# Gather offsets stored as 16-bit numbers, two to a register load

## The chip, the cores and the metric

The kernel runs on one core of a Trainium2 chip. The metric is device time in microseconds for the whole program, from start to end; lower is better. Five engines work beside each other, each with an instruction stream of its own: PE (TensorE, matrix products), ACT (ScalarE), DVE (VectorE), POOL (GpSimd) and SP (SyncE, which here issues the transfers). They wait for each other only through semaphores. Each stream also carries instructions that the engine's sequencer does alone: loads of registers from memory, register arithmetic, waits.

## The reference

Eight images of 256 channels, 64 by 64 pixels, pass two layers, each added to its input after a group norm. Layer 0 is a linear attention with 5x5 depthwise convolutions. Layer 1, which the change touches, is a sparse attention plus a linear one, with 4 heads of 64 channels and the 4096 pixels taken as 64 blocks of 64 tokens:

```python
q, k, v = split(einsum('oc,bcl->bol', qkv_w, gn(x)))    # 4 heads, 64 blocks, 64 tokens, 64 channels
blk_scores = einsum('bhnd,bhmd->bhnm', q.mean(tokens), k.mean(tokens))
_, lut = top_k(blk_scores, 6)                           # 6 key blocks for each query block
kg, vg = k[lut], v[lut]
o_s = softmax(q @ kg.T / 8) @ vg                        # over 6 * 64 keys
o_l = linear attention of q over the other 58 blocks
out = out_w @ (o_s + o_l @ proj_lw.T + proj_lb)
```

## The kernel before

All is float32. For each image (8 of them, two in each turn of a hardware loop of four) layer 0 is worked off in two halves, and then layer 1 head by head. For each head there is a token stage (L750 to L764: q, k, v of 16 pairs of token tiles, turned and stored), then the **pair loop**, then the linear attention and the turning of the outputs (L829 to L875).

Keys and values of all 64 blocks lie side by side in the tile KVB, 129 columns to a block (KVW = 64 of k, 64 of v, a one), in the lower 64 partitions and again in the upper 64. The pair loop takes 32 pairs (NP) of query blocks. For each pair 2 x 6 key blocks must be gathered from KVB into one of four buffers G (GD = 4): for either block of the pair three into the lower partitions and three into the upper. A gather is an on-chip copy whose source column is read from a register:

- POOL copies the first three of either block to the lower half: 6 copies a pair (L539 to L548).
- ACT copies the fourth to the upper half: 2 copies (L1045 to L1054).
- DVE copies the fifth and sixth: 4 copies (L1304 to L1313).

The 6 offsets of a block (its index times 129, at most LAST = 63 x 129 = 8127) are computed by L1245 as int32 numbers, 8 to a block, and moved by a transfer (L403) into one row, IDXR. From there each engine loads its registers, once a pair, with one register load (L540, L1046, L1305). `pair_offsets` gives the 16 words of a pair. `snap` then fixes a register's value as an operand; it compiles to a move. Together with the multiplication by 4 and the addition of the tile's base it stands in one fused register instruction in front of each copy (L545, L1052, L1311).

The order of a pair is written out by hand. On PE (L821): scores of pair p (L793, waits for all three gathers), the probabilities of pair p-1 turned (L804), their product with the values of pair p-2 (L815), which frees a buffer G for pair p+2. DVE takes the maxima of the scores (L1317), ACT their exp (L1060) and the copy of the turned probabilities (the helper at L951). ACT and DVE gather two pairs ahead (LEAD): DVE loads offsets, takes the maxima, gathers (L1352 to L1357); ACT copies probabilities, loads offsets, does exp, gathers (L1081 to L1089). POOL does nothing but gather, and may be up to four pairs ahead:

```python
for p in range(NP):
    pool.load(pool_regs, pair_offsets(hl, p)[:, :, 0:3])
    if p >= GD:
        pool.wait_ge(s_o, hd * NP + (p - GD + 1))
        settle(pool)
```

Of the kernel before, what the change touches and what calls it, by code (L numbers as in the profile page):

```python
# [17 lines left out]

F32 = mybir.dt.float32
I32 = mybir.dt.int32  # L20
U32 = mybir.dt.uint32
ALU = mybir.AluOpType
# [3 lines left out]
P = 128  # L26
# [8 lines left out]
NH, D = 4, 64  # L35
NBLK = L // D
TOPK = 6
D1 = D + 1
KVW = D + D1
NP = NBLK // 2  # L40
QUADS = NP // 4
GD = 4
LEAD = 2
# [52 lines left out]
def build(nc, x, w0, taps, wp, w1, wo, lw, lb, consts, out, n_batch):  # L96
    with ExitStack() as ctx:
# [24 lines left out]
        class Region:  # L122
# [3 lines left out]
            def take(self, n):  # L126
# [43 lines left out]
        l1 = Region(arena, ARENA)  # L170
        KVB = l1.take(NBLK * KVW)
# [10 lines left out]
        IDXR = ROW[0:1, :].bitcast(I32)  # L182
        gathered = l1.take(GD * 6 * KVW)
        G = [gathered[:, k * 6 * KVW:(k + 1) * 6 * KVW].rearrange("p (b i n) -> p b i n", b=2, i=3)
             for k in range(GD)]
# [8 lines left out]
        COMP = l1.take(NH * NBLK)[0:D, :]  # L194
        IUF = l1.take(8 * NH)
        IDXF = l1.take(8 * NH)[0:D, :]
        IDX = l1.take(8 * NH)[0:D, :].bitcast(I32)
        IU = IUF[0:D, :].bitcast(U32)

        def chunk_of(tile, c):  # L200
# [58 lines left out]
        s_idx = sem("block_indices")  # L259
        s_ir = [sem(f"indices_in_row{i}") for i in range(2)]  # L260
# [43 lines left out]
            for e in range(2):  # L304
                eng.wait_ge(s_free[e], b * IT + 2 + count(i, e))

        def pair_offsets(hl, p):

            at = hl * 8 * NBLK + 16 * p
            return IDXR[:, at:at + 16].rearrange("o (b k) -> o b k", b=2)  # L310

        def wait_filled(eng, b, i):

# [2 lines left out]
        LAST = (NBLK - 1) * KVW  # L316
# [8 lines left out]
        def _(sp):  # L325
# [11 lines left out]
            with sp.Fori(0, n_batch // 2) as pair:  # L337
                for half in range(2):
                    b = sp.snap(2 * pair + half)
# [44 lines left out]
                    for h in range(NH):  # L384
                        hd, hl = b * NH + h, h % 2

                        def q_to_upper(q):
                            if q < 2:
                                sp.wait_ge(s_tbe, hd * TP + 2 * q + 2)
                            else:  # L390
                                sp.wait_ge(s_s, hd * NP + 4 * (q - 1))
                            sp.dma_start(QU[:, q % 2 * CH:(q % 2 + 1) * CH], QO[hl][0:D, q * CH:(q + 1) * CH]
                                         ).then_inc(s_qu[q % 2], 16)

                        def turn_kv(blocks):
                            for m in blocks:
                                if m % 8 == 0:
                                    sp.wait_ge(s_kvd, hd * 8 + m // 8 + 1)
                                sp.dma_start(KVM[m:m + 1, :, :], KVD[:, m, :]).then_inc(s_rel[m % 8], 16)

                        if h >= 2:
                            sp.wait_ge(s_o, hd * NP - NP)
                        sp.dma_start(IDXR[:, hl * 8 * NBLK:(hl + 1) * 8 * NBLK].rearrange("o (n k) -> o n k", k=8),  # L403
                                     IDX[:, 8 * h:8 * h + 8]).then_inc(s_ir[hl], 16)

                        def k_to_upper(j):
                            sp.wait_ge(s_tbe, hd * TP + 2 * j + 2)
                            sp.dma_start(kvb[D:P, 8 * j:8 * j + 8, 0:D],
                                         kvb[0:D, 8 * j:8 * j + 8, 0:D]).then_inc(s_kd[j % 2], 16)

                        for gr in range(4):
                            sp.wait_ge(s_raw, hd * TP + 4 * (gr + 1))
                            v = VN[gr % 2].rearrange("p (t n) -> p t n", t=8)[:, :, 0:D]
                            blocks = kvb.rearrange("p (t u) n -> p t u n", u=2)[:, 8 * gr:8 * gr + 8]
                            for u in range(2):
                                for side in range(2):
                                    sp.dma_start(blocks[D * side:D * (side + 1), :, u, D:2 * D],
                                                 v[D * u:D * (u + 1)]).then_inc(s_vd[gr % 2], 16)
                            for j in range(max(0, 2 * gr - 2), 2 * gr if gr < 3 else 8):
                                k_to_upper(j)  # L420
                        q_to_upper(0)
                        q_to_upper(1)
                        for q in range(2, QUADS):
                            turn_kv(range(16 * (q - 2), min(16 * (q - 1), NBLK)))
                            q_to_upper(q)
# [23 lines left out]
        @block.gpsimd  # L449
        def _(pool):  # L450
            pool.wait_ge(s_bias, 2)
            pool_regs = [pool.alloc_register(f"offset{j}") for j in range(6)]

            def clear_halo(j):

# [8 lines left out]
            with pool.Fori(0, n_batch // 2) as pair:  # L464
                for half in range(2):
                    b = pool.snap(2 * pair + half)
# [50 lines left out]
                    for hp in range(2):  # L517
                        for h in (2 * hp, 2 * hp + 1):
                            hd, hl = b * NH + h, h % 2
# [17 lines left out]
                            pool.wait_ge(s_ir[hl], (b * 2 + hp + 1) * 16)  # L537
                            settle(pool)
                            for p in range(NP):  # L539
                                pool.load(pool_regs, pair_offsets(hl, p)[:, :, 0:3])  # L540
                                if p >= GD:
                                    pool.wait_ge(s_o, hd * NP + (p - GD + 1))
                                    settle(pool)
                                for j in range(6):
                                    off = pool.snap(pool_regs[j], min_val=0, max_val=LAST)  # L545
                                    last = pool.tensor_copy(G[p % GD][0:D, j // 3, j % 3, :],  # L546
                                                            KVB[0:D, bass.ds(off, KVW)])
                                last.then_inc(s_gp, 1)  # L548
                        for k in range(8):
                            i = 2 * k  # L550
# [398 lines left out]
        def _(act):  # L949
            def copy(o, i):  # L950
                return nc.scalar.activation(o, i, ACT.Copy)  # L951
# [16 lines left out]
            with act.Fori(0, n_batch // 2) as pair:  # L968
                for half in range(2):
# [44 lines left out]
                    for hp in range(2):  # L1014
                        act.wait_ge(s_xp, b * XADDS + 16 + 8 * hp)
                        settle(act)
                        for h in (2 * hp, 2 * hp + 1):
# [25 lines left out]
                                store_turned(p)  # L1043

                            def load_offsets(p):  # L1045
                                act.load(act_regs, pair_offsets(hl, p)[:, :, 3:4])  # L1046

                            def gather(p):
                                if p >= GD:
                                    act.wait_ge(s_o, hd * NP + (p - GD + 1))  # L1050
                                for blk in range(2):
                                    off = act.snap(act_regs[blk], min_val=0, max_val=LAST)  # L1052
                                    last = copy(G[p % GD][D:P, blk, 0, :], KVB[D:P, bass.ds(off, KVW)])
                                last.then_inc(s_ga, 1)  # L1054

                            def exp(p):
# [19 lines left out]
                            act.wait_ge(s_ir[hl], (b * 2 + hp + 1) * 16)  # L1076
                            settle(act)
                            for p in range(LEAD):
                                load_offsets(p)
                                gather(p)  # L1080
                            for p in range(NP + 1):  # L1081
                                if p >= 1:
                                    store_probs(p - 1)
                                if p + LEAD < NP:
                                    load_offsets(p + LEAD)
                                if p < NP:
                                    exp(p)
                                if p + LEAD < NP:
                                    gather(p + LEAD)  # L1089
                            for r in range(4):  # L1090
                                act.wait_ge(s_cq, hd * 5 + r + 1)
                                copy(KVQ[:, :, 16 * r:16 * r + 8],
# [12 lines left out]
        def _(dve):  # L1105
            def copy(o, i):
                return nc.vector.tensor_copy(o, i)  # L1107
# [4 lines left out]
            dve.wait_ge(s_wo, 2)  # L1112
            nc.vector.tensor_copy(BIAS, PS[:, 2:4, 0]).then_inc(s_bias, 1)
            dve.sem_inc(s_free[1], 2)
            dve_regs = [dve.alloc_register(f"offset{k}") for k in range(4)]
            MOMENTS = 6
            DVE_N = 2 * MOMENTS + 4 + 4 * NCH + 3 + 7
            mv = MV.rearrange("p (k s) -> p k s", k=KT)
# [39 lines left out]
            with dve.Fori(0, n_batch // 2) as pair:  # L1158
                for half in range(2):
# [82 lines left out]
                                                   SC[0:D, h * NBLK:(h + 1) * NBLK])  # L1242
                    order.after(last)

                    nc.vector.tensor_scalar(IDX, IU, float(KVW), None, ALU.mult).then_inc(s_idx, 1)  # L1245

                    order.after(copy(IDXF, IU))
                    for k in range(TOPK):
# [8 lines left out]
                    for hp in range(2):  # L1257
                        for h in (2 * hp, 2 * hp + 1):
# [43 lines left out]
                                last.then_inc(s_cmp, 1)  # L1302

                            def load_offsets(p):  # L1304
                                dve.load(dve_regs, pair_offsets(hl, p)[:, :, 4:6])  # L1305

                            def gather(p):
                                if p >= GD:
                                    dve.wait_ge(s_o, hd * NP + (p - GD + 1))
                                for j in range(4):  # L1310
                                    off = dve.snap(dve_regs[j], min_val=0, max_val=LAST)  # L1311
                                    last = copy(G[p % GD][D:P, j // 2, 1 + j % 2, :], KVB[D:P, bass.ds(off, KVW)])
                                last.then_inc(s_gd, 1)  # L1313

                            def maxima(p):
# [31 lines left out]
                            dve.wait_ge(s_ir[hl], (b * 2 + hp + 1) * 16)  # L1347
                            settle(dve)
                            for p in range(LEAD):
                                load_offsets(p)  # L1350
                                gather(p)
                            for p in range(NP):  # L1352
                                if p + LEAD < NP:
                                    load_offsets(p + LEAD)
                                maxima(p)
                                if p + LEAD < NP:
                                    gather(p + LEAD)  # L1357
                                if p >= 6 and p % 4 == 2:
                                    normalise((p - 6) // 4)
                            normalise(QUADS - 1)  # L1360
# [90 lines left out]
```

## Time and profile before

| | |
|---|---|
| time, median of 3 | 9,544.37 us (9,543.76 to 9,558.14) |
| the profiled execution | 9,540.7 us, span 9,538.9 us, mean granted clock 0.898 |
| busy PE, DVE, ACT, POOL | 83%, 52%, 37%, 34% |
| chain that ended last | PE 37%, issue 32%, POOL 13%, DVE 7% |

### The profile page before, as it was taken

The numbers are of one execution on the slowest core, as the hardware profiler recorded it, in microseconds if no ns is written. First come the engines' busy times: TensorE is split into PE (matmuls) and PEld (weight loads), VectorE is DVE, ScalarE is ACT, GpSimd is POOL, SyncE is SP. The second block draws the span as 40 slices with busy tenths as digits, with TensorE's granted clock in tenths as the row PEclk, the third lists the DMA queues.
The fourth block names the chain that finished last, engine by engine and source line by source line (L and its number), as shares of the span: only waits on it lengthen the run. The fifth ranks groups of instructions, "written<-read, shape, count | busy, mean of one in ns | idle before, by whom it ended". The sixth has DMA issues, their size and how long they took to land.

```text
span 9538.9 us, 191259 instructions
## 1 busy us (share of the span) xinstructions
PE 7960.4 (83%) x58476; PEld 5494.8 (58%) x58476; DVE 4952.7 (52%) x11779; ACT 3515.8 (37%) x8599; POOL 3224.9 (34%) x8100
## 2 busy tenths in 40 slices
PE   8977899777997789977899778997789977899788
PEld 5655566555665556655566555665556655566555
DVE  3465544655446554465544655446554465544655
ACT  1145521445214452144421444214442145421454
POOL 2323333333332333333333243333433324333243
PEclk9988899888998889988899888998889988899788
DMA  2112121121211222111121112211122111221212
GB/s 95 62 26 39 46 84 62 29 37 47 83 62 29 37 47 82 62 32 36 50 78 62 32 35 52 76 62 34 34 54 74 62 33 35 56 71 62 38 31 60
DMA packets 828762, 497.70 MB, mean 52 GB/s; under 512 B 591312, under 2 KB 788112, under 8 KB 825424
## 3 DMA queue, kind: packets, MB, share of 16 engines
q1 hardware_dynamic: 827728, 485.16, 19.8%
q8 instruction: 497, 8.14, 0.4%
q14 instruction: 537, 4.40, 0.2%
HBM read 68.68 MB, written 33.55 MB: 11 GB/s over the span
## 4 chain that ended last, share of the span: by engine, by line
PE 37%; issue 32%; POOL 13%; DVE 7%; POOLq 4%; DMA 3%; ACT 2%; SPq 1%; DVEq 1%; ACTq 0%
PE PS L608 11%; POOL arena L546 9%; PE PS L668 7%; DVE arena L1194 4%; DMA arena<-arena 3%; POOL arena L531 3%; PE PS L625 3%; PE PS L648 3%; PE PS L882 2%; POOLq L540 2%; POOLq L545 2%; PE PS L691 1%; PE PS L693 1%; PE PS L804 1%; PE PS L636 1%
## 5 line engine op out<-in xcount | busy, mean ns | idle before, releaser
L951 ACT ACTIVATE arena<-PS 128x384 f32<-128x384 f32 (+5 forms) x3552 | 1461.1, 440 | 2607.1 <-PE PS L608 594.9
L546 POOL COPY arena<-arena 64x129 f32 x6144 | 1530.8, 293 | 1128.6 <-issue 827.6
L608 PE MATMUL PS<-arena 128*128 128x256 f32 x6144 | 1360.7, 380 | 46.2 <-DMA arena<-arena 45.9
L608 PEld LDWEIGHTS PS<-arena 128*128 128x128 f32 x6144 | 1156.5, 189 | 271.6 <-issue 98.5
L486 POOL TENSOR_TENSOR arena<-arena 128x512 f32<-128x512 f32 x768 | 803.7, 1069 | 1495.8 <-PE PS L608 1477.7
L1107 DVE COPY arena<-PS 64x260 f32<-64x260 f32 (+2 forms) x1272 | 634.6, 515 | 1296.3 <-PE PS L608 523.7
L793 PE MATMUL PS<-arena 64*64 64x192 f32 x8192 | 687.9, 409 | 723.5 <-POOL arena L546 485.2
L1107 DVE COPY arena<-arena 64x129 f32 x4096 | 786.4, 254 | 442.4 <-PE PS L815 217.2
L1317 DVE TENSOR_REDUCE SM<-PS 128x1 f32<-128x384 f32 x1024 | 571.1, 558 | 682.8 <-PE PS L793 366.2
L492 POOL TENSOR_TENSOR BUF<-BUF,arena 128x512 f32<-128x512 f32 x256 | 358.8, 1402 | 1673.7 <-ACT arena L987 1673.7
L1194 DVE RECIPROCAL arena<-arena 128x512 f32<-128x512 f32 x256 | 857.4, 3349 | 115.8 <-ACT arena L999 114.5
L531 POOL TENSOR_TENSOR arena<-arena,SM 128x256 f32<-128x256 f32 x512 | 314.4, 614 | 1673.0 <-DVE SM L1268 1673.0
L757 PE MATMUL PS<-W,BUF 128*128 128x192 f32 x4096 | 825.9, 350 | 6.6 <-issue 6.6
L804 PE MATMUL PS<-CST,arena 128*128 128x128 f32 x3072 | 654.9, 330 | 152.2 <-ACT arena L1060 145.9
L793 PEld LDWEIGHTS PS<-arena 64*64 64x64 f32 x8192 | 266.2, 152 | 859.4 <-issue 835.1
L1060 ACT ACTIVATE arena<-PS,SM 128x384 f32<-128x384 f32 x1024 | 595.1, 581 | 432.4 <-DVE SM L1317 391.3
L757 PEld LDWEIGHTS PS<-W,BUF 128*128 128x128 f32 x4096 | 695.7, 200 | 42.9 <-issue 13.0
L668 PE MATMUL PS<-BUF,W 128*128 128x512 f32 x1536 | 677.5, 603 | 36.7 <-DVE BUF L1170 30.1
L804 PEld LDWEIGHTS PS<-CST,arena 128*128 128x128 f32 x3072 | 370.3, 160 | 538.5 <-ACT arena L1060 447.6
L815 PE MATMUL PS<-arena 128*64 128x65 f32 x12288 | 652.1, 248 | 2.3
L815 PEld LDWEIGHTS PS<-arena 128*64 128x64 f32 x12288 | 500.8, 153 | 209.5 <-issue 203.1
L951 ACT ACTIVATE arena<-arena 64x129 f32 x2048 | 519.5, 300 | 197.0 <-DMA arena<-arena 139.9
(102 smaller groups left out, 9926.8 us busy)
## 6 DMA issues: line engine op xcount, KB each, us to landing
arena<-arena SPq DMA_DIRECT2D x1792, 128.0 KB, 3.3
arena<-arena SPq DMA_DIRECT2D x768, 144.5 KB
BUF<-in_x SPq DMA_DIRECT2D x18, 2048.0 KB, 11.8
arena<-arena SPq DMA_DIRECT2D x2048, 16.2 KB, 3.6
out<-BUF SPq DMA_DIRECT2D x64, 512.0 KB, 2.6
arena<-in_taps SPq DMA_DIRECT2D x96, 288.0 KB, 3.6
W<-in_w SPq DMA_DIRECT2D x2, 768.0 KB, 5.9
WP<-in_wp SPq DMA_DIRECT2D x1, 512.0 KB, 5.0
```

The costliest lines, as they stand in the source:

```text
L486: last = pool.tensor_tensor(o, tap, mix, ALU.mult)
L531: pool.tensor_tensor(feat, feat, rc.unsqueeze(3).broadcast_to([P, 2, 2, D]), ALU.mult).then_inc(s_nrm, 1)
L546: last = pool.tensor_copy(G[p % GD][0:D, j // 3, j % 3, :], KVB[0:D, bass.ds(off, KVW)])
L608: last = nc.tensor.matmul(bank(i)[:, a * 256:(a + 1) * 256], lhsT=TW[n % 2][:, a * CH + k * P:a * CH + (k + 1) * P], rhs=src[:, k // 2:k / ...
L668: last = nc.tensor.matmul(bank(i), lhsT=W0[:, kt, (2 * j + g) * P:(2 * j + g + 1) * P], rhs=XN[:, kt, c * CH:(c + 1) * CH], start=(kt == 0 ...
L757: last = nc.tensor.matmul(PS[:, p % 2, u * 3 * D:(u + 1) * 3 * D], lhsT=XN[:, kt, t * P:(t + 1) * P], rhs=W1[:, kt, h, :], start=(kt == 0) ...
L793: last = nc.tensor.matmul(PS[D * blk:D * (blk + 1), 2 * (p % 2) + side, 0:3 * D], lhsT=(lower, upper)[side][:, cols], rhs=G[p % GD][rows, ...
L804: last = nc.tensor.transpose(PS[:, 4 + p % 2, i * P:(i + 1) * P], PR[p % 2][:, i * P:(i + 1) * P], ident)
L815: last = nc.tensor.matmul(PS[D * blk:D * (blk + 1), 6 + q % 2, p % 4 * D1:(p % 4 + 1) * D1], lhsT=PT[p % 2][:, i * P + D * blk:i * P + D * ...
L951: return nc.scalar.activation(o, i, ACT.Copy)
L1107: return nc.vector.tensor_copy(o, i)
L1194: order.after(nc.vector.reciprocal(DN[c % 2], DN[c % 2]))
```

## The change

The offsets are written as int16 numbers, so a block's eight take four words instead of eight, and the row of a head is half as long. Each engine loads whole words: POOL two words per block (offsets 0 to 3) instead of three, DVE one instead of two, ACT one as before (it needs offset 3, in the upper half of the second word). A new helper `offset` takes one offset out of a word: a snap of the word, a shift right by 16 or a mask with 0xffff, and a snap of the result. On POOL all six are taken out behind the load and before the wait for a free buffer; on ACT and DVE behind the load as well, so in front of exp and of the maxima. The copies, their number and their order stay.

```diff
-        IDX = l1.take(8 * NH)[0:D, :].bitcast(I32)
+        IDX = l1.take(4 * NH)[0:D, :]
...
-        def pair_offsets(hl, p):
-
-            at = hl * 8 * NBLK + 16 * p
-            return IDXR[:, at:at + 16].rearrange("o (b k) -> o b k", b=2)
+        def pair_words(hl, p):
+
+            at = hl * 4 * NBLK + 8 * p
+            return IDXR[:, at:at + 8].rearrange("o (b k) -> o b k", b=2)
+
+        def offset(eng, reg, high):
+
+            word = eng.snap(reg, min_val=0, max_val=LAST << 16 | LAST)
+            return eng.snap((word >> 16 if high else word & 0xffff).with_bounds(min_val=0, max_val=LAST))
...
-                        sp.dma_start(IDXR[:, hl * 8 * NBLK:(hl + 1) * 8 * NBLK].rearrange("o (n k) -> o n k", k=8),
-                                     IDX[:, 8 * h:8 * h + 8]).then_inc(s_ir[hl], 16)
+                        sp.dma_start(IDXR[:, hl * 4 * NBLK:(hl + 1) * 4 * NBLK].rearrange("o (n k) -> o n k", k=4),
+                                     IDX[:, 4 * h:4 * h + 4].bitcast(I32)).then_inc(s_ir[hl], 16)
...
-            pool_regs = [pool.alloc_register(f"offset{j}") for j in range(6)]
+            pool_regs = [pool.alloc_register(f"offsets{j}") for j in range(4)]
...
-                                pool.load(pool_regs, pair_offsets(hl, p)[:, :, 0:3])
+                                pool.load(pool_regs, pair_words(hl, p)[:, :, 0:2])
+                                offs = [offset(pool, pool_regs[2 * (j // 3) + j % 3 // 2], j % 3 == 1) for j in range(6)]
                                 if p >= GD:
                                     pool.wait_ge(s_o, hd * NP + (p - GD + 1))
                                     settle(pool)
                                 for j in range(6):
-                                    off = pool.snap(pool_regs[j], min_val=0, max_val=LAST)
                                     last = pool.tensor_copy(G[p % GD][0:D, j // 3, j % 3, :],
-                                                            KVB[0:D, bass.ds(off, KVW)])
+                                                            KVB[0:D, bass.ds(offs[j], KVW)])
...
-                                act.load(act_regs, pair_offsets(hl, p)[:, :, 3:4])
+                                act.load(act_regs, pair_words(hl, p)[:, :, 1:2])
+                                return [offset(act, act_regs[blk], True) for blk in range(2)]
...
-                    nc.vector.tensor_scalar(IDX, IU, float(KVW), None, ALU.mult).then_inc(s_idx, 1)
+                    nc.vector.tensor_scalar(IDX.bitcast(I16), IU, float(KVW), None, ALU.mult).then_inc(s_idx, 1)
...
-                                dve.load(dve_regs, pair_offsets(hl, p)[:, :, 4:6])
+                                dve.load(dve_regs, pair_words(hl, p)[:, :, 2:3])
+                                return [offset(dve, dve_regs[j // 2], j % 2) for j in range(4)]
```

## Rows read from the trace of the kernel before

**Rows 1.** The page: the chain that ended last, shares of the span by engine.

```profile
PE 37%; issue 32%; POOL 13%; DVE 7%; POOLq 4%; DMA 3%; ACT 2%; SPq 1%; DVEq 1%; ACTq 0%
```

**Rows 2.** Stretches: busy PE, PEld, DVE, ACT, POOL; granted clock, DMA share, GB/s.

```profile
594.00:670.00 76.00, 57.15 (x709) 34.57 (x709) 44.43 (x170) 48.62 (x123) 45.09 (x182) 0.84 0.13 25
670.00:700.00 30.00, 27.89 (x336) 24.40 (x337) 10.54 (x33) 8.63 (x16) 0.15 (x2) 0.77 0.01 2
```

**Rows 3.** Timeline of POOL, first head: start, us, what, idle time before it.

```profile
601.28 1.48 POOL L546 COPY arena<-arena 64x129 f32 x6 [2.61 <-PE PS L815]
...
654.80 1.48 POOL L546 COPY arena<-arena 64x129 f32 x6 [0.78 <-issue]
657.11 1.48 POOL L546 COPY arena<-arena 64x129 f32 x6 [0.83 <-issue]
...
666.64 1.48 POOL L546 COPY arena<-arena 64x129 f32 x6 [0.82 <-issue]
```

**Rows 4.** Chain of waits from 652 to 657 us: start, us, what.

```profile
652.21 0.03 POOLq L542
...
652.29 0.02 POOLq L321
652.37 0.04 POOLq L545
...
652.49 0.04 POOLq L545
...
654.52 0.03 POOLq L542
```

**Rows 5.** Register loads by line: ns min/median/max; the x32 are the first head's.

```profile
L540 POOLq TENSOR_LOAD <-arena x1024: 1405/1411/3739, 587.8 to 9471.5; - x171
L1046 ACTq TENSOR_LOAD <-arena x32: 472/476/753, 591.3 to 664.9; - x32
L1305 DVEq TENSOR_LOAD <-arena x1024: 982/987/1378, 591.4 to 9470.4; - x171
```

**Rows 6.** Timeline of PE, one pair at either clock.

```profile
641.76 0.92 PE L793 MATMUL PS<-arena 64*64 64x192 f32 x8 [0.29 <-POOL arena L546]
642.60 0.90 PE L804 MATMUL PS<-CST,arena 128*128 128x128 f32 x3
...
644.29 0.92 PE L793 MATMUL PS<-arena 64*64 64x192 f32 x8
...
665.96 0.56 PE L793 MATMUL PS<-arena 64*64 64x192 f32 x8 [0.58 <-POOL arena L546]
666.45 0.55 PE L804 MATMUL PS<-CST,arena 128*128 128x128 f32 x3
666.93 0.57 PE L815 MATMUL PS<-arena 128*64 128x65 f32 x12
```

**Rows 7.** L546 in the first head: its idle time, and who waited for it.

```profile
  PE PS L815: 9.5, 8
...
  PE PS L793: 15.4, 22
```

**Rows 8.** Register instructions by line: durations in ns min/median/max.

```profile
L545 POOLq FUSED_REGOPS  x6144: 44/44/56, 590.6 to 9473.7; - x199
...
L542 POOLq ALU_OP  x888: 32/32/35, 603.9 to 9472.9; - x178
...
L464 POOLq MOVE  x5: 29/34/45, 18.9 to 7164.3; - x5
...
L1316 DVEq ALU_OP  x992: 40/40/45, 597.5 to 9473.8; - x199
```

**Rows 9.** Timeline of ACT: copy of the probabilities, exp.

```profile
646.07 0.49 ACT L951 ACTIVATE arena<-PS 128x384 f32<-128x384 f32 x1 [0.77 <-PE PS L804]
646.72 0.58 ACT L1060 ACTIVATE arena<-PS,SM 128x384 f32<-128x384 f32 x1 [0.15 <-DVE SM L1317]
```

**Rows 10.** Chain of waits at the start of the first head's pair loop.

```profile
591.36 1.23 DVEq L1305
```

More of the change, by code:

```diff
@@ L19 @@
 F32 = mybir.dt.float32
+I16 = mybir.dt.int16
 I32 = mybir.dt.int32
@@ L1045, in load_offsets, with gather @@
                             def load_offsets(p):
-                                act.load(act_regs, pair_offsets(hl, p)[:, :, 3:4])
-                            def gather(p):
+                                act.load(act_regs, pair_words(hl, p)[:, :, 1:2])
+                                return [offset(act, act_regs[blk], True) for blk in range(2)]
+                            def gather(p, offs):
                                 if p >= GD:
@@ L1051, in gather @@
                                 for blk in range(2):
-                                    off = act.snap(act_regs[blk], min_val=0, max_val=LAST)
-                                    last = copy(G[p % GD][D:P, blk, 0, :], KVB[D:P, bass.ds(off, KVW)])
+                                    last = copy(G[p % GD][D:P, blk, 0, :], KVB[D:P, bass.ds(offs[blk], KVW)])
                                 last.then_inc(s_ga, 1)
@@ L1078, in _ @@
                             for p in range(LEAD):
-                                load_offsets(p)
-                                gather(p)
+                                gather(p, load_offsets(p))
                             for p in range(NP + 1):
@@ L1084, in _ @@
                                 if p + LEAD < NP:
-                                    load_offsets(p + LEAD)
+                                    offs = load_offsets(p + LEAD)
                                 if p < NP:
@@ L1088, in _ @@
                                 if p + LEAD < NP:
-                                    gather(p + LEAD)
+                                    gather(p + LEAD, offs)
                             for r in range(4):
@@ L1114, in _ @@
             dve.sem_inc(s_free[1], 2)
-            dve_regs = [dve.alloc_register(f"offset{k}") for k in range(4)]
+            dve_regs = [dve.alloc_register(f"offsets{k}") for k in range(2)]
             MOMENTS = 6
@@ L1304, in load_offsets, with gather @@
                             def load_offsets(p):
-                                dve.load(dve_regs, pair_offsets(hl, p)[:, :, 4:6])
-                            def gather(p):
+                                dve.load(dve_regs, pair_words(hl, p)[:, :, 2:3])
+                                return [offset(dve, dve_regs[j // 2], j % 2) for j in range(4)]
+                            def gather(p, offs):
                                 if p >= GD:
@@ L1310, in gather @@
                                 for j in range(4):
-                                    off = dve.snap(dve_regs[j], min_val=0, max_val=LAST)
-                                    last = copy(G[p % GD][D:P, j // 2, 1 + j % 2, :], KVB[D:P, bass.ds(off, KVW)])
+                                    last = copy(G[p % GD][D:P, j // 2, 1 + j % 2, :], KVB[D:P, bass.ds(offs[j], KVW)])
                                 last.then_inc(s_gd, 1)
@@ L1349, in _ @@
                             for p in range(LEAD):
-                                load_offsets(p)
-                                gather(p)
+                                gather(p, load_offsets(p))
                             for p in range(NP):
                                 if p + LEAD < NP:
-                                    load_offsets(p + LEAD)
+                                    offs = load_offsets(p + LEAD)
                                 maxima(p)
                                 if p + LEAD < NP:
-                                    gather(p + LEAD)
+                                    gather(p + LEAD, offs)
                                 if p >= 6 and p % 4 == 2:
```

## The prediction

> **What bounds the kernel now.** I read the views in this order. The page first: TensorE is busy 83% of the span (the table), but the chain that ended last is almost a third "issue" and 13% POOL, so for part of the time something other than TensorE sets the pace [rows 1]. Then the stretches of one head: in the loop over 32 pairs TensorE is busy 57 of 76 us, in the stretch behind it 27.9 of 30 [rows 2]. Only the pair loop and its start load offsets; it runs 32 times, 32 x 76 = 2,430 us, a quarter of the span. The rest of the program the diff does not touch.
>
> In the pair loop the timeline of POOL shows six copies of 1.48 us together, and then about 0.8 us without any. From the start of one group of six to the next is 2.31 us (654.80 to 657.11) [rows 3]. What fills it is read from the chain of waits [rows 4]: register addition at 652.21, wait at 652.29, the first address computation at 652.37, the next at 652.49; the next round begins at 654.52, 2.31 us later. One load of registers takes 1.41 us [rows 5]. So POOL's instruction stream itself, not its copies, is the period: 0.03 (gap behind the load) + 0.08 (addition) + 0.08 (wait) + 6 x 0.118 (address computation and copy; they start 0.12 apart) + 1.41 (load) = 2.31 us. The copies (1.48 us) run beside it, most of them beside the load.
>
> TensorE's own work per pair is 0.56 + 0.55 + 0.57 = 1.68 us at a granted clock of 2.4 GHz; at 1.2 GHz scores take 0.92 and the turning 0.90, and from one pair's scores to the next are 2.53 us [rows 6]. So at 2.4 GHz POOL's 2.31 us sets the pace, and TensorE waits for L546: 15.4 us in 22 waits in this head [rows 7]; at 1.2 GHz TensorE does, and POOL waits for L815 (9.5 us in 8 waits). From the gather of the fifth pair to that of the last (601.28 to 666.64) are 65.4 us for 27 periods [rows 3], 2.42 each: the floor of 2.31, plus 0.11 for loads that last longer now and then, and for waits.
>
> **The change, part by part.** *The loads.* Two words took 476 ns on ACT, four 987 on DVE, six 1,411 on POOL [rows 5]: 235 to 247 ns a word, with nothing visible that stays fixed. POOL goes from six words to four: 4 x 235 = 940, saves 0.47 us. DVE goes from four to two, about 0.49, saves 0.50. ACT keeps two words and saves nothing. The Trainium skill's page "Runtime: NRT & Kernel Launch" (Instruction fetch mechanics) gives some 200 ns a register even in bulk; by that, an estimate, POOL would save 0.40 where the rows say 0.47, and the sum would be 27 x 32 x 0.07 = 60 us higher. Its page "DMA: Bandwidth & Descriptors" (Latency and other measured facts) puts a floor of some 600 ns under such a load, by which DVE would save only 0.39 and each head start 0.3 us later, 10 us in all; ACT's 476 ns contradicts it.
>
> *The unpacking.* Each of POOL's six offsets now needs a snap of the word (a move) and a shift or a mask; the second snap takes the result as it is. Before, the move stood in one fused instruction with the multiplication and addition of the address, 44 ns with everything in it. In the compiled program of before, the fused instructions consist of moves, additions, multiplications and a remainder; no shift or mask stands anywhere, so no row prices one or shows it fused. I choose: not fused, and since they now lie between the moves, they leave the moves alone too. That is 12 lone instructions per pair on POOL. A lone move took 34 ns (29 to 45), a lone addition 32 [rows 8], and from the addition's start to the next instruction's are 76 to 80 ns [rows 4]. 12 x 0.077 = 0.92 us. Cheap end: 0.032 each with no gap, 0.38. Dear end: a shift or mask at twice an addition's busy time, 6 x 0.032 more, 1.12. I take 0.92, as every lone register instruction of before stands at that distance. The fused instruction loses its move: 12 ns lie between three operations (44) and one (32), so 6 ns each, 0.04 saved for six.
>
> POOL's period: 0.03 + 0.92 + 0.08 + 0.08 + 6 x 0.112 + 0.94 = 2.72 us against 2.31, 0.41 more. Of the 0.11 above the floor, the long loads' share stays (a long one is 0.28 longer even on ACT's two words, 753 against 476 ns [rows 5], so not by the word), while waits for TensorE mostly go, since 2.72 exceeds its 2.53; I keep 0.08. So 2.80 against 2.42: 27 x 0.38 = 10.3 us a head.
>
> *ACT.* Two offsets, four lone instructions between its load and exp, 4 x 0.077 = 0.31 later. From the PT copy to exp are 0.65 us today (646.07 to 646.72) [rows 9], then about 0.95. The round exp (0.58), probabilities turned (0.90 at the low clock), copy starts, 0.95 again, is 2.43 and some 0.1 for semaphores: 2.55, under POOL's 2.72. Hidden; without POOL it would bind at 1.2 GHz.
>
> *DVE.* Saves 0.50, adds eight lone instructions of 40 ns busy [rows 8] and the same gap of 0.045: 0.68; net 0.18 a pair. In the loop this hides behind POOL. At the start it does not: DVE's load of 1.23 us and its gather lead to the first scores [rows 10], and two more such rounds to the third pair. Three times 0.18, and POOL's four rounds ahead at 2.56 instead of 2.15, which use up its lead: POOL's fifth gather then starts at 0.3 to 0.9 us later. I take 0.5.
>
> *The rest.* The multiplication now writes 16-bit numbers, once per image, the same 32 columns; the eight row transfers move half the bytes and are waited for long after they land: nothing. The registers' count changes nothing that a row shows.
>
> *Sum.* Per head 10.3 + 0.5 = 10.8 us, x 32 = 345 us. The profiled execution took 9,540.7 us (span 9,538.9), 3.7 under the median of 9,544.4: 9,544 + 345 = 9,890 us, 3.6% slower. With the cheap end of the lone instructions the period would be 2.18, and TensorE's and ACT's rounds would bind: that is the second rival's case. Between them, a distance of 0.068 each (instead of 0.077) gives 2.61 and 9,890 - 27 x 32 x 0.11 = 9,795. The dear end gives 9,890 + 27 x 32 x 0.20 = 10,063. TensorE will idle more in the loop, whose granted clock is 0.84, and 0.77 in the 30 us behind it [rows 2]; should it enter that stretch more often at 1.2 GHz, 1 us a head, 32 in all, is within the range. Range 9,790 to 10,070.
>
> **The rivals.** *First: all is fused.* The 12 moves, shifts and masks stand together behind the load and are packed into two instructions. At 6 ns per further operation and two distances of 0.08 they cost about 0.24; POOL's period is 2.04, and ACT's round loses little. At 2.4 GHz the loop then runs at some 2.1, at 1.2 GHz still at 2.5: mean near 2.25, 27 x 32 x 0.17 = 147 less: 9,400 us, faster. It decides as soon as the unpacking costs under POOL's saving, 0.47 + 0.04 = 0.51 us. Against it: no fused instruction of before holds such an operation. 9%.
>
> *Second: only the six shifts and masks stand alone,* the moves cost nothing. 0.46 against 0.51 saved: the period is 2.26, at most 27 x 32 x 0.05 = 43 us are won, and ACT's later exp at the low clock gives part of it back: 9,500 to 9,560. 6%.
>
> *Third: loads do not shrink,* because of a fixed price. Then POOL's period is 3.19: 27 x 32 x 0.85 = 734 us, 10,280. The three durations in proportion speak against it. 2%.
>
> *Fourth: the unpacking is hidden* because TensorE at 1.2 GHz sets the pace anyway. It would hold where POOL stays under 2.53; with 2.72 it does not, and TensorE waits for POOL already today. Then 9,544 within its own 20 us. 2%.
>
> **How the numbers follow.** My forecast, 12 lone instructions at some 77 ns, has 0.81, and of it 0.77 lies in the range; the first and second rivals lie below it, the third above. From no change a measurement of this kernel can tell 0.2%, 19 us. Faster: the first rival and half of the second, 0.12. Same: the rest of the second and the fourth, 0.05. Slower: 0.83.
>
> **What would show it.** Right: POOL's register load at 0.94 us, DVE's near 0.49, ACT's unchanged; 12 further register instructions a pair on POOL, 8 on DVE, 4 on ACT, each near 77 ns from its neighbour; groups of six copies 2.7 to 2.8 us apart in nearly all pairs, TensorE waiting for POOL's copies at both clocks, its busy share in the loop falling from 75% to about 66%; POOL's waits for L815 gone. Wrong: few lone register instructions, or these at another distance; a load that does not scale; or scores that wait for ACT or DVE instead.

## The result, and the profile after

The changed kernel took 9,515.67 us (median of 6 runs, 9,505.81 to 9,522.64) beside 9,546.11 for the kernel before on the same chip: a ratio of 0.9964, 95% interval 0.9951 to 0.9977. It is 0.36% faster, 30 us, where 3.6% slower was forecast. The profiled execution has a span of 9,513.6 us and a mean granted clock of 0.901 (before: 0.898).

In the page's chain, part of POOL's share has moved from its copies to its sequencer (POOL 13% and POOLq 4% in [rows 1]):

```profile
PE 37%; issue 32%; POOL 10%; POOLq 7%; DVE 7%; DMA 3%; SPq 2%; ACT 2%; DVEq 1%; ACTq 0%
```

Register loads and register instructions by line, ns min/median/max, beside [rows 5] and [rows 8]. L546, L1052 and L1310 are the loads, L315 is the snap of the word in `offset`, L552 the copy of POOL with what its address needs, L821 the product with the values, L799 the scores.
```profile
L546 POOLq TENSOR_LOAD <-arena x1024: 965/969/3272, 586.7 to 9445.4; - x171
...
L1052 ACTq TENSOR_LOAD <-arena x1024: 468/475/843, 589.7 to 9445.4; - x171
...
L1310 DVEq TENSOR_LOAD <-arena x1024: 507/511/890, 589.8 to 9444.8; - x171
...
L315 POOLq FUSED_REGOPS  x1024: 126/148/166, 589.1 to 9446.4; - x171
L315 ACTq FUSED_REGOPS  x1024: 47/47/116, 590.4 to 9445.9; - x171
L315 DVEq FUSED_REGOPS  x1024: 120/148/176, 590.6 to 9445.3; - x171
...
L552 POOLq FUSED_REGOPS  x6144: 37/42/93, 589.3 to 9447.6; - x199
L552 POOL COPY arena<-arena x6144: 284/288/402, 589.5 to 9448.0; 64x129 f32 x199
L552 POOLq ALU_OP  x4096: 32/32/39, 589.3 to 9447.5; - x196
...
  PE PS L821: 267.6, 256
...
  PE PS L799: 491.7, 653
```

The loads are as forecast: 0.969 us for four words, 0.511 for two on DVE, ACT's unchanged. The unpacking is not. There are 1,024 pairs. On L315 stands one fused instruction to a pair: six moves (each compiled as the minimum of a register with itself), and from the fifth pair on with them the threshold addition in front of the wait. Of the shifts and masks, only 4,096 instructions are seen alone, four a pair: these are the masks. The two shifts of a pair do not appear as instructions of their own. The compiled program holds them as divisions by 65536, fused with the multiplication by 4 and the addition of the tile's base, 83 to 93 ns on L552 (37 to 42 without the division). So there are 5 further register instructions a pair, of which one takes the addition's place, and not 12.

The chain of waits over one period of POOL, beside [rows 4]:

```profile
652.93 0.41 POOLq L546
653.34 0.24 POOL arena L552
653.58 0.35 issue
653.93 0.15 POOLq L315
654.08 0.05 issue
654.14 0.07 issue
654.21 0.03 POOLq L552
...
654.38 0.09 POOLq L552
654.47 0.11 POOL arena L552
...
655.22 0.41 POOLq L546
```

From load to load are 2.29 us, 2.31 before. The load begins at 652.93, the moves at 653.93; the first mask is at 654.21, and the next load at 655.22. Read in three parts: 1.00 for the load (before 1.44), 0.28 from the moves over the wait to the first address (0.16 before), 1.01 for the addresses of six copies (0.71 before). That is -0.44, +0.12 and +0.30: -0.02 us. Of the 0.30, each of the four masks adds 0.054 us between one address and the next (172 ns where 118 stood), and each of the two divisions 0.041 (159 ns). The starts of the groups of copies say the same, beside [rows 3]:

```profile
606.33 1.48 POOL L552 COPY arena<-arena 64x129 f32 x6 [0.82 <-issue]
608.62 1.47 POOL L552 COPY arena<-arena 64x129 f32 x6 [0.81 <-issue]
```

Over all heads the median period is 2.294 us (before 2.314). From the first scores of a head to its last are 73.15 us on average (before 74.38): 1.23 us, 32 times, 39 us. The two profiled executions are 25 us apart (9,538.9 and 9,513.6), so the rest of the program took 14 us back; why is not shown. The 1.23 us have two sources. One is POOL's period, 27 x 0.02 = 0.54 by the median and 0.75 by the mean (from the fifth gather to the last 65.21 us before, 64.45 now). The other is the start, which I had forecast the wrong way round: the scores of pairs 2 and 3 follow their predecessors after 1.35 and 2.31 us, where 1.59 and 2.51 stood before, 0.44 less. Together they make 1.19 of the 1.23.

### The profile page after: what moved, and what is told of

The parts are those of the page before. It is cut to its first block, busy times and chain, and to the rows that moved or that the text cites. A ratio compares the mean times of both kernels' runs of the same rounds, so it can differ in the third digit from the quotient of the medians.

```text
span 9513.6 us, 197595 instructions
## 1 busy us (share of the span) xinstructions
PE 7942.4 (83%) x58476; PEld 5493.4 (58%) x58476; DVE 5014.4 (53%) x11779; ACT 3511.1 (37%) x8599; POOL 3216.6 (34%) x8100
## 4 chain that ended last, share of the span: by engine, by line
PE 37%; issue 32%; POOL 10%; POOLq 7%; DVE 7%; DMA 3%; SPq 2%; ACT 2%; DVEq 1%; ACTq 0%
PE PS L614 11%; PE PS L674 7%; POOL arena L552 6%; DVE arena L1199 4%; POOL arena L537 3%; DMA arena<-arena 3%; PE PS L631 3%; POOLq L546 3%; PE PS L654 3%; POOLq L552 2%; PE PS L888 2%; PE PS L810 1%; PE PS L697 1%; PE PS L699 1%; POOLq L315 1%
## 5 line engine op out<-in xcount | busy, mean ns | idle before, releaser
L552 POOL COPY arena<-arena 64x129 f32 x6144 | 1523.4, 290 | 1099.2 <-issue 828.9
L799 PE MATMUL PS<-arena 64*64 64x192 f32 x8192 | 682.6, 406 | 761.6 <-POOL arena L552 491.7
L1112 DVE COPY arena<-arena 64x129 f32 x4096 | 848.4, 253 | 538.4 <-PE PS L821 315.6
L799 PEld LDWEIGHTS PS<-arena 64*64 64x64 f32 x8192 | 264.8, 151 | 896.9 <-issue 875.0
L821 PE MATMUL PS<-arena 128*64 128x65 f32 x12288 | 641.8, 246 | 2.3
L821 PEld LDWEIGHTS PS<-arena 128*64 128x64 f32 x12288 | 491.9, 151 | 203.7 <-issue 197.4
## 6 DMA issues: line engine op xcount, KB each, us to landing
BUF<-in_x SPq DMA_DIRECT2D x18, 2048.0 KB, 11.9
```

The lines of the kernel that those rows point to most:

```text
L552: last = pool.tensor_copy(G[p % GD][0:D, j // 3, j % 3, :], KVB[0:D, bass.ds(offs[j], KVW)])
L799: last = nc.tensor.matmul(PS[D * blk:D * (blk + 1), 2 * (p % 2) + side, 0:3 * D], lhsT=(lower, upper)[side][:, cols], rhs=G[p % GD][rows, ...
L821: last = nc.tensor.matmul(PS[D * blk:D * (blk + 1), 6 + q % 2, p % 4 * D1:(p % 4 + 1) * D1], lhsT=PT[p % 2][:, i * P + D * blk:i * P + D * ...
```

## The experiments

Each is timed against the kernel before on the same chip. "Period" is the median distance of POOL's groups of copies from the fifth pair on, "mean period" the mean, both worked out from their starts in all heads.

**The forecast's structure.** All moves, shifts and masks are lone and in the order in which the forecast had them:

```diff
-            word = eng.snap(reg, min_val=0, max_val=LAST << 16 | LAST)
-            return eng.snap((word >> 16 if high else word & 0xffff).with_bounds(min_val=0, max_val=LAST))
+            word, out = new(eng, 2)
+            eng.reg_mov(word, reg)
+            eng.reg_alu(out, word, 16 if high else 0xffff, ALU.arith_shift_right if high else ALU.bitwise_and)
+            return eng.snap(out, donate=True, min_val=0, max_val=LAST)
```

> All three engines unpack as the prediction had it: behind the load, each offset with a move and a shift or mask that stand alone. POOL has 12 lone register instructions a pair, DVE 8, ACT 4. Theory A (POOL's instruction stream is the period of the pair loop, and the forecast failed because the change compiles to fewer lone instructions): POOL's period is 0.97 + 0.03 + 0.16 + 6 x 0.11 = 1.82 us and 12 distances; at 0.077 us each 2.75 and about 9,870 us, at 0.060 each, as the four masks of the changed kernel show, 2.54 and about 9,690 us. Rival B (the unpacking is hidden, whatever its length, since TensorE sets the pace): within 20 us of the changed kernel, 9,500 to 9,540.

Measured: 9,804.27 us, ratio 1.0272 [1.0257, 1.0288], granted clock 0.865, period 2.571. The time is above the 9,690 us expected for 60 ns an instruction, though the distance is the expected one: the period is 0.03 longer, and the mean period lies 0.10 us above the median as before (2.670; before 2.415), where the expectation let most of that go. The two lines of register instructions, and part of the chain of waits:

```profile
L323 POOLq MOVE  x6144: 29/29/34, 587.6 to 9718.5; - x199
...
L324 POOLq ALU_OP  x6144: 32/35/39, 587.7 to 9718.5; - x199
```

```profile
651.08 0.03 POOLq L323
651.11 0.03 issue
651.14 0.04 POOLq L324
651.17 0.03 issue
651.20 0.03 POOLq L323
651.23 0.03 issue
651.26 0.04 POOLq L324
```

A move and the shift or mask behind it take 0.12 us together: 61 and 64 ns by their starts in nanoseconds, where the forecast took 77. Twelve of them cost 0.745 us and not 0.92. So had the compiled program been the one that I assumed, the kernel would be 2.7% slower: the direction hung on the fusing, and not on the distance.

**The change on POOL alone, and on ACT and DVE alone.** The row of offsets holds both forms, and each engine loads its own:

```diff
-                                pool.load(pool_regs, pair_words(hl, p)[:, :, 0:2])
-                                offs = [offset(pool, pool_regs[2 * (j // 3) + j % 3 // 2], j % 3 == 1) for j in range(6)]
+                                pool.load(pool_regs, pair_words(hl, p)[:, :, 4:7])
```

(the second of the two; in the first, ACT and DVE load 32-bit words in the same way)

> Only POOL takes its offsets from packed words; ACT and DVE load 32-bit offsets as before. Theory A: POOL's period is 2.29 us against 2.31, 27 x 32 x 0.02 = 17 us less than before, so about 9,529; scores of the second and third pair of a head are no earlier than before. Rival C (what was gained comes from DVE's shorter load at a head's start and not from POOL): 9,546, no change.

> ACT and DVE use packed words, POOL loads six 32-bit offsets as before. Theory A: POOL's period stays at 2.31, the loop's steady part too; DVE's load of 0.51 instead of 0.99 us brings the first scores and the two next pairs about 0.4 us forward per head, of which POOL's lead keeps a part: 5 to 14 us less than before, 9,532 to 9,541. Rival C: the whole gain of 30 us, 9,516. Rival D (POOL alone): 9,546.

Measured: POOL alone 9,532.96 us, ratio 0.9984 [0.9975, 0.9993], period 2.295. ACT and DVE alone 9,533.32 us, 0.9987 [0.9978, 0.9996], period 2.314 as before; here the scores of pairs 2 and 3 come after 1.50 and 2.24 us, with POOL alone after 1.53 and 2.56. The two parts have about equal shares, and 0.16% + 0.13% is the whole within the intervals. POOL's part is the period, DVE's is the start.

**The smaller load taken away.** The changed kernel, but POOL loads six words and uses four:

```diff
-                                pool.load(pool_regs, pair_words(hl, p)[:, :, 0:2])
+                                pool.load(pool_regs, pair_words(hl, p)[:, :, 0:3])
```

> The changed kernel, but POOL loads six words of which it uses four. Theory A: the load costs 0.44 us more and lies on POOL's period, 2.29 + 0.44 = 2.73; the waits for TensorE go, so per pair 0.36 to 0.40 us more in the mean, 27 x 32 times: 9,830 to 9,860 us. Rival B (TensorE sets the pace, POOL's load is hidden): 9,516, unchanged.

Measured: 9,957.23 us, ratio 1.0435 [1.0419, 1.0451]. The line of the load, two groups of copies, and span and clock:

```profile
L546 POOLq TENSOR_LOAD <-arena x1024: 1405/1410/3763, 586.8 to 9885.6; - x171
```

```profile
644.09 1.47 POOL L552 COPY arena<-arena 64x129 f32 x6 [1.25 <-issue]
646.82 1.47 POOL L552 COPY arena<-arena 64x129 f32 x6 [1.25 <-issue]
```

```profile
core 0: 9955.4 us, clock 0.818
```

The period is 2.73 us, 0.44 above that of the changed kernel, which is the price of the two words (1,410 ns against 969). Per head 27 x 0.44 = 11.9, and 1.24 us later to the fifth gather: 13.1, where 13.3 more were measured between first and last scores, 426 us in all. The time is about 100 us above what was expected for the load's price; the mechanism is the expected one, and its size per pair too, but every pair pays it (the mean period rises by 0.45 us, 2.387 to 2.835, where 0.36 to 0.40 was expected). The load that is saved is thus worth some 440 us, and the unpacking gives nearly all of it back: 0.42 of 0.44 us a pair.

**The moves taken away.** In the changed kernel and in the kernel before, registers are allotted anew at each load and handed over as they are:

```diff
-            word = eng.snap(reg, min_val=0, max_val=LAST << 16 | LAST)
...
+            return [eng.snap(reg, donate=True, min_val=0, max_val=LAST << 16 | LAST) for reg in regs]
...
```

> The kernel before with 32-bit offsets, each register used as it was loaded, with no move (fresh registers for each load). The fused instruction in front of a copy has two operations instead of three, 37 ns instead of 44. Theory A (POOL's instruction stream is the period while TensorE runs at 2.4 GHz, some two thirds of the loop): POOL's period 2.31 - 6 x 0.007 = 2.27 us, 32 heads x 21 pairs x 0.042 = 28 us less, about 9,520, as much as the whole change gave. Rival E (so small a saving drowns in what TensorE and the long loads set): 9,548, no change.

> The changed kernel without the six moves that POOL makes behind its load (194 ns with the threshold's addition; the addition alone takes 76), nor those of ACT and DVE. Theory A: POOL's period 2.29 - 0.12 = 2.17 us; 32 x 21 x 0.12 = 80 us less than the changed kernel, about 9,435. Rival F (with POOL at 2.29 the other engines' rounds are already as long, so a shorter stream on POOL brings nothing): 9,516.

Measured: the kernel before without moves 9,510.23 us, 0.996 [0.9947, 0.9974]; the changed one without them 9,433.17, 0.9884 [0.9869, 0.9899], period 2.174. Both as expected. In the kernel before the fused instruction falls from 44 [rows 8] to 37 ns, and the period from 2.314 to 2.268:

```profile
L553 POOLq FUSED_REGOPS  x6144: 37/37/37, 591.7 to 9449.3; - x199
```

So 0.04 us a pair, without packing anything, give what the whole change gives (36 us and 30). In the changed kernel the moves cost 82 us: 0.12 us a pair on POOL, and on all engines together a fifth gather 0.47 us earlier in each head. Of the 113 us by which this kernel is under the kernel before, 36 come without packing; between the two kernels without moves, packing is worth 77 us.

**The mask written as a remainder,** on top of that:

```diff
-            return (word >> 16 if high else word & 0xffff).with_bounds(min_val=0, max_val=LAST)
+            return (word >> 16 if high else word % 65536).with_bounds(min_val=0, max_val=LAST)
```

> As the one without moves, and the low half taken by a remainder (modulo 65536) instead of a mask, so that it fuses with the address as the division does: a copy with its own fused instruction took 158 ns in the changed kernel, one with a lone mask 172. Theory A: POOL's period 2.17 - 4 x 0.014 = 2.11 us, a further 38 us, about 9,400. Rival F: no gain over the one without moves.

Measured: 9,397.04 us, 0.9846 [0.9833, 0.986], period 2.061. No register instruction stands alone on the line of the copy any more, and the fused ones, remainder or division included, take 76 ns in the median:

```profile
L563 POOLq FUSED_REGOPS  x6144: 70/76/98, 586.6 to 9322.4; - x199
```

This is the part of the masks in the failed step, by itself: a mask stands alone in the compiled program, and adds 54 ns between one address and the next; the same value as a remainder merges, and adds 32 (150 ns from one address to the next, where 118 stood before).

**Three block numbers to a word,** so that POOL loads two words and DVE two:

```diff
+            digit = (word % 64, word // 64 % 64, word // 4096)[k]
+            return (digit * KVW).with_bounds(min_val=0, max_val=LAST)
```

> Three block numbers of 6 bits to a word, made into offsets by division, remainder and multiplication in the fused instruction: POOL, ACT and DVE load two words each, no moves. Theory A: POOL's load 0.48 instead of 0.97 us, six copies at 0.165 to 0.21; POOL's period 1.74 us, below the others' rounds. ACT's round (copy, load, exp, probabilities turned) is about 2.0 us at 2.4 GHz, and TensorE needs 2.53 at 1.2 GHz, so the loop then stands at these: 32 x 21 x 0.3 = 200 us less than the changed kernel, 9,250 to 9,350. Rival G (DVE's round or a chain across engines binds at about 2.1): no faster than 9,390.

Measured: 9,415.35 us, 0.9854 [0.9841, 0.9868], no faster than the last one, though POOL's load is down to 0.499 us. The rival had the time (no faster than 9,390); most of the cause is one that neither side had named. What holds the gain is seen in the timeline of PE, in the run before this one (the remainder) and in this one:

```profile
637.88 0.92 PE L810 MATMUL PS<-arena 64*64 64x192 f32 x8 [3.46 <-DMA arena<-arena]
```

```profile
643.10 0.92 PE L811 MATMUL PS<-arena 64*64 64x192 f32 x8 [3.60 <-DMA arena<-arena]
```

The scores of the 21st pair wait 3.5 us for a transfer. In the mean of all heads they come 5.28 and 5.51 us behind their predecessors, where most others have 2.0 to 2.2; in the kernel before, 2.59, in the changed one 2.62, and without its moves already 3.89. The timeline of SP in the run with the remainder says which transfer. L415 are single rows of the keys and values on their way to the linear part, L408 brings four pairs' query rows to the upper partitions:

```profile
600.52 10.77 SPq L415 DMA_DIRECT2D arena<-arena  x16
611.40 0.53 SPq L408 DMA_DIRECT2D arena<-arena  x1
612.04 10.96 SPq L415 DMA_DIRECT2D arena<-arena  x16
623.11 0.53 SPq L408 DMA_DIRECT2D arena<-arena  x1
623.75 10.45 SPq L415 DMA_DIRECT2D arena<-arena  x16
```

16 rows and one transfer of queries take SP 11.5 to 11.7 us to issue (600.52 to 612.04, 612.04 to 623.75). Four pairs last 4 x 2.06 = 8.3 us at the new period, so SP falls behind by some 3.3 us with each group, and by the sixth the queries are late. In the kernel before four pairs last 4 x 2.42 = 9.7 us against 12 us of issuing, 2.4 behind with each group, and that just sufficed.

**The row transfers spread out,** some 11 in front of each group instead of 16 in front of four of them, in both of these kernels:

```diff
-                            turn_kv(range(16 * (q - 2), min(16 * (q - 1), NBLK)))
+                            turn_kv(range(NBLK * (q - 2) // 6, NBLK * (q - 1) // 6))
```

> The kernel without the moves and with the remainder, and the 64 row transfers that turn the keys' halves issued in six parts of 10 or 11 over six pairs of each group, where it was four parts of 16. Theory H (the transfer of the query rows for pair 20 stands on SyncE's queue behind the row transfers, 0.66 us each, and lands late: pair 20 has a period of 5.3 us where its neighbours have 2.1): with fewer rows ahead of it the period of pair 20 falls back to 2.1 to 2.5 us, about 3 us a head, 32 times: 9,397 - 96 = about 9,300 us, POOL then the period in every pair. Rival J (the queue as a whole is full, so that the rows left for later make another transfer late, that of pairs 24 to 31 or the one ahead of the linear part): the late pair only moves, and the time is 9,380 us or more.

> The kernel with three block numbers of 6 bits to a word (POOL loads two words), with the row transfers issued in six parts too. Theory H: pair 20 is freed as well, and what is left is TensorE or POOL, whichever is longer in each pair (POOL's stream for a pair about 1.9 us, TensorE's about 2.1 us at the granted clock): 9,230 to 9,320 us, below the run with the same spreading and three words. Rival J: 9,390 us or more, as without the spreading.

Measured: with the remainder 9,288.12 us (9,283.01 to 9,292.49), ratio 0.9728 [0.9715, 0.9742]; with three numbers to a word 9,276.7, 0.9717 [0.9704, 0.973]. The 21st pair has 2.08 us in the first, and a head's scores span 66.77 us instead of 70.12: 32 x 3.35 = 107 us, of 109 measured. SP's timeline, a group now 8.5 to 8.6 us:

```profile
603.31 7.69 SPq L415 DMA_DIRECT2D arena<-arena  x11
611.32 0.49 SPq L408 DMA_DIRECT2D arena<-arena  x1
611.85 7.00 SPq L415 DMA_DIRECT2D arena<-arena  x11
```

The two are only 11 us apart, though POOL's load is 0.47 us shorter in the second. The reason is in who waits for whom. On the line of POOL's copies, three numbers to a word, its idle time by releaser, and who waited for it (L833 frees the buffer, L811 are the scores):

```profile
  PE PS L833: 659.2, 856
...
  PE PS L811: 48.4, 166
```

POOL waits for TensorE in 856 of the 1,024 pairs, and TensorE hardly for POOL, where in the first its scores waited for the copies 811 times, 460 us in all. POOL is no longer the bound. TensorE itself waits for ACT, in nearly every pair (L822 turns the probabilities, L1078 is exp; us in total, times, longest):

```profile
PE PS L822 <- ACT arena L1078: 402.0, 891, 1.5
```

So the round of scores, maxima, exp and turning across the engines has become part of the pace, as the rival to the three-number kernel had said ("a chain across engines"); no run here shortens it.

**The spreading alone,** in the kernel before and in the changed one:

> The kernel before with nothing changed but the row transfers, in six parts of 10 or 11. In the kernel before, the pair that waits for the late query rows in the faster versions has a mean period of 2.6 us where its neighbours have 2.3. Theory H (a transfer whose lateness shows only where POOL's stream is shorter): 0.2 to 0.5 us a head back, 32 times: 9,530 to 9,545 us. Rival K (the transfers cost the pair loop something else as well, in every version): below 9,500 us.

> The changed kernel with nothing else altered but the row transfers, in six parts of 10 or 11. Theory H: as in the kernel before, 0 to 0.5 us a head back: 9,500 to 9,515 us beside 9,516. Rival K: below 9,470 us.

Measured: 9,544.61 us, ratio 0.9998 [0.9989, 1.0007], and 9,511.85, ratio 0.9961 [0.9947, 0.9974], against 0.9964 without it. There is no gain in either. In the kernel before, the 21st pair falls from 2.59 to 2.32 us, but the scores of a head span 74.36 us as before (74.38). The late transfer costs only once POOL's stream is shorter, and then 109 us.

## Why the prediction was wrong

What held:

- **POOL's instruction stream is the period.** Every kernel above moves its time with it. By the median period: 2.73 us 9,957; 2.57 9,804; 2.31 9,546; 2.29 9,516; 2.17 9,433; 2.06 9,397, until the late transfer takes over.
- **The loads.** Forecast 0.94 and 0.49 us, measured 0.969 and 0.511. The page "Runtime: NRT & Kernel Launch" of the Trainium skill (Instruction fetch mechanics) has about 200 ns a register; here the third and fourth word cost 229 to 235 each (0.499 us for two, 0.970 for four), so the rows were the better guide. The floor of some 600 ns in the Trainium skill's page "DMA: Bandwidth & Descriptors" (Latency and other measured facts) is not seen: two words took 0.475 to 0.511 us.
- **The threshold:** the first rival put the turn at 0.51 us of unpacking. Without the 0.04 for the moves that leave the address instructions, that is 0.47. Counted in this way the unpacking cost 0.42 (0.12 + 0.30) against 0.44 saved by the load, and the kernel is faster.

The cost was 0.42 us a pair where, counted in the same way, 0.88 was forecast (0.92 less 0.04 for the moves that leave the address instructions). That no row of before showed a shift or mask was true, but it was read as if it spoke for "lone", while it spoke for neither. With 0.81 on that case, the chances were far too sure.

Of the rivals, the second comes nearest in the time (9,500 to 9,560) but not in the mechanism: the moves are not free (0.12 us), and two of the six operations do not stand alone, though they cost too (0.041 us each). That its time and the measured one lie close is luck in part. The first, with everything fused, had 9,400 and had its size right: the kernel without moves and with the remainder is that case, at 9,397. It came by another sum, though: a mean period of 2.25 was forecast and 2.28 measured, with the late transfer in it, so the 27 periods brought 3.5 us a head and not 4.6; the fifth gather came 1.0 us earlier (13.71 to 12.71), which it had left out. Its price of 6 ns for each further merged operation was too low: the six moves cost 0.12 us together, and a division or remainder 0.03 to 0.04 each.

A second term was mis-sized: 77 ns for a lone register instruction. Back to back they take 61 to 64. The 76 to 80 ns of [rows 4] are from an addition to a wait and from a wait to an address, another pair of kinds. With 0.745 instead of 0.92, the sum of the forecast's own case would have been 9,890 - 27 x 32 x 0.175 = 9,740; 9,804 were measured. Of the 64 us between, 43 are the mean period: 2.670, where this sum has 2.625 and a base of 2.42 for 2.415. The later start of a head was right for this case, 0.49 us (13.71 to 14.20) where 0.5 was forecast. The last 20 are not accounted for.

The third mis-sized term is the start of a head: 0.5 us later forecast, 0.42 us earlier measured at the fifth gather (13.71 to 13.29 us behind the first load). DVE saves 0.476 us on its load and pays with one fused instruction of 148 ns and two lone masks. This is 32 x 0.42 = 13 us, nearly half of the gain.

ACT's later exp was costed at nothing. No row contradicts it, but no run here tested it alone.

## What to carry to other kernels

Before costing register arithmetic, count what the compiled program holds: whether an operation merges into a fused register instruction decided the sign here (a net 0.42 us a pair, or 0.70 with all twelve alone, against 0.44 saved), and a mask written as a remainder (9,433 to 9,397 us) or a move avoided (9,546 to 9,510) was worth as much as this whole change. When one engine's stream is the period, shortening it soon runs into what was just in time: compare what each queue must issue per period with the new period, as 11.6 us of transfers against four pairs of 2.1 us here. The last 109 us cost one changed line, which alone was worth nothing.

## What the runs showed of the hardware that was not expected

- The price of register instructions in a stream: on POOL a move takes 29 ns, a shift or mask 32 to 35, and each starts 61 to 64 ns from its neighbour. A fused instruction takes 37 to 42 ns with a multiplication and an addition, 44 with a move as well, 148 with six moves and an addition, and 70 to 98 with a multiplication, an addition and a division or remainder.
- TensorE's granted clock was the lower the longer it had to wait for POOL. The mean over the span was 0.920 with the rows spread and the remainder, 0.901 in the changed kernel, 0.865 with twelve lone instructions and 0.818 with the six-word load, while TensorE's work was the same. The difference lies nearly all in the pair loops: worked out over the 32 of them, from first scores to last, the clock was 0.92, 0.86, 0.76 and 0.61 in the same order, and 0.92 to 0.90 outside them. In the slowest of them the loop of the first head stood at 0.66, where [rows 2] have 0.84:

```profile
594.00:670.00 76.00, 59.63 (x605) 35.50 (x605) 42.24 (x153) 42.39 (x109) 39.25 (x159) 0.66 0.12 25
```

What of the times is due to the clock is not separated by these runs. Within the loop it costs little while POOL is the period, as with six words, where 13.1 of 13.3 us a head are accounted for without it.
